# A graph network's counting walk: the one-hot matrices of the last of every eight steps made on GpSimd

### What is the reference?

```python
def _L0_gnn_ref(embeds, qW, kW, vW, rows, cols):
    q = (embeds[rows] @ qW).reshape(e, HEADS, dh)
    k = (embeds[cols] @ kW).reshape(e, HEADS, dh)
    v = (embeds[cols] @ vW).reshape(e, HEADS, dh)
    exp_s = jnp.exp(jnp.clip(jnp.einsum('ehd,ehd->eh', q, k), -10.0, 10.0))
    norms = segment_sum(exp_s, rows)[rows]
    res = segment_sum((exp_s / (norms + 1e-08))[:, :, None] * v, rows)
    return embeds + res

def _gat_layer(x, src, dst, W, a_src, a_dst, b):          # three of them
    h = (x @ W).reshape(N, H, C)
    e = leaky_relu((h * a_src).sum(-1)[src] + (h * a_dst).sum(-1)[dst], 0.2)
    alpha = softmax of e over the edges of each dst
    return segment_sum(h[src] * alpha[:, :, None], dst).reshape(N, H * C) + b

edge_index = jnp.stack([src, dst])
x = _layernorm(x + _L0_gnn_ref(x, L0_gnn_qW, L0_gnn_kW, L0_gnn_vW, src, dst))
x = _layernorm(x + _L1_gnn_ref(x, edge_index, ...))
```

### What was edited?

VectorE's instruction covers seven of the eight steps of a group; GpSimd makes the eighth with four `tensor_scalar` comparisons of 128 columns, behind a small copy of its four values. `hot` and `vals` have the steps as an outer dimension, so that VectorE's seven steps lie in one stretch. TensorE waits for GpSimd ahead of each eighth step. GpSimd starts on a part of `hot` under the same condition as VectorE.

```diff
--- before.py
+++ after.py
@@ -53,6 +53,8 @@
     WB = 16
     WBLOCKS = WALK // WB
     SNAP = WB // 2
+
+    OWN = SNAP - 1
     HC = HEADS * HS + 2 * HEADS
     STEPS = NB // FB * NB
     IDLE = 3
@@ -149,8 +151,10 @@
         with stage() as span:
             w_pad = sb("w_pad", [P, 3, P], F32, span)
 
-            vals = sb("vals", [P, 2 * WBLOCKS, 4, SNAP, 2], BF16, span)
+            vals = sb("vals", [P, 2 * WBLOCKS, SNAP, 4, 2], BF16, span)
             stair = sb("stair", [P, P], BF16, span)
+            mine = sb("mine", [P, 2 * WBLOCKS, 4], F32, span)
+            current = sb("current", [P, 4, 4], F32, span)
             rank_i = sb("rank_i", [P, 640], I32, span)
             rank = sb("rank", [P, 640], F32, span)
             with stage() as part:
@@ -178,7 +182,7 @@
                 g_f = sb("g_f", [P, 4, 4], F32, part)
                 shift_i = sb("shift_i", [P, 7], I32, part)
             with stage() as part:
-                hot = sb("hot", [P, 4, 4, SNAP, P], BF16, part)
+                hot = sb("hot", [P, 4, SNAP, 4, P], BF16, part)
                 held = sb("held", [P, 4, 2, SNAP, P], F32, part)
         with stage() as span:
 
@@ -259,6 +263,9 @@
         s_got = sem("s_got")
         s_prep = sem("s_prep")
         s_hot = sem("s_hot")
+        s_hotp = sem("s_hotp")
+        s_mine = sem("s_mine")
+        s_current = sem("s_current")
         s_step = [sem(f"s_step{i}") for i in range(2)]
         s_snap = [sem(f"s_snap{i}") for i in range(2)]
         s_held = [sem(f"s_held{i}") for i in range(4)]
@@ -375,6 +382,14 @@
                 return 6 + a % 2
             return 8 + ((a >> (low - LANE_LEVELS)) + (a >> (this - LANE_LEVELS))) % 2
 
+        def one_hots(eng, blk, at, half, lo, hi):
+
+            n = (hi - lo) * 4
+            return eng.tensor_tensor(hot[:, at, lo:hi].rearrange("p t r (j two) -> p (t r) j two", two=2),
+                                     stair[:].rearrange("p (j two) -> p j two", two=2).unsqueeze(1).to_broadcast([P, n, P // 2, 2]),
+                                     vals[:, bass.ds(2 * blk + half, 1), lo:hi].rearrange("p b t r two -> p (b t r) two").unsqueeze(2)
+                                     .to_broadcast([P, n, P // 2, 2]), ALU.is_equal)
+
         def both(ap):
             return ap.rearrange("p (h f) -> p h f", h=2)
 
@@ -531,6 +546,22 @@
             pool.sem_inc(s_amax, 1)
             pool.sem_inc(s_pooled, 2)
             pool.sem_inc(s_kept, RING)
+            pool.wait_ge(s_prep, 1)
+            nc.gpsimd.tensor_copy(mine[:], vals[:, :, OWN, :, 0]).then_inc(s_mine, 1)
+            pool.wait_ge(s_mine, 1)
+            with pool.Fori(0, WBLOCKS // 2) as i:
+                for k in range(2):
+                    blk = i * 2 + k
+                    for half in range(2):
+                        for x in range(2):
+                            pool.wait_ge(s_step[x], SNAP * blk + SNAP // 2 * (half + 1) + 1)
+                        nc.gpsimd.tensor_copy(current[:, 2 * k + half, :], one(mine[:, bass.ds(2 * blk + half, 1), :])).then_inc(s_current, 1)
+                        pool.wait_ge(s_current, 2 * blk + half + 1)
+                        stand(pool)
+                        for r in range(4):
+                            last = nc.gpsimd.tensor_scalar(hot[:, 2 * k + half, OWN, r, :], stair[:],
+                                                           current[:, 2 * k + half, r:r + 1], None, ALU.is_equal)
+                        last.then_inc(s_hotp, 1)
 
             with pool.Fori(0, NFC) as c:
                 with pool.Fori(0, NB // RING) as i:
@@ -682,6 +713,8 @@
                     for t in range(WB):
                         if t % SNAP == 0:
                             pe.wait_ge(s_hot, 2 * blk + t // SNAP + 1)
+                        if t % SNAP == OWN:
+                            pe.wait_ge(s_hotp, 2 * blk + t // SNAP + 1)
                         x = t % 2
                         at = 2 * k + t // SNAP
                         back = (at, t % SNAP - 2) if t % SNAP >= 2 else ((at - 1) % 4, t % SNAP - 2 + SNAP)
@@ -689,7 +722,7 @@
                         pe.wait_ge(s_snap[x], SNAP * blk + t // 2 + 1)
                         for kk, tt in (back, (at, t % SNAP)):
                             for h in range(2):
-                                last = nc.tensor.matmul(acc[:, x + t // 2 % 2 * 2, 0:P], hot[:, kk, 2 * h, tt, :], hot[:, kk, 2 * h + 1, tt, :],
+                                last = nc.tensor.matmul(acc[:, x + t // 2 % 2 * 2, 0:P], hot[:, kk, tt, 2 * h, :], hot[:, kk, tt, 2 * h + 1, :],
                                                         start=False, stop=False, skip_group_check=True)
                         last.then_inc(s_step[x], 1)
 
@@ -1229,7 +1262,7 @@
             link(nc.vector.tensor_scalar(got[:], got[:], P - 1, None, ALU.bitwise_and))
             link(nc.vector.scalar_tensor_tensor(pick[:, 0:2, :], at_cell[:].unsqueeze(1).to_broadcast([P, 2, WALK]), -float(P), high[:],
                                                 ALU.mult, ALU.add))
-            by_step = vals[:].rearrange("p b (h s) t two -> p s h b t two", s=2)
+            by_step = vals[:].rearrange("p b t (h s) two -> p s h b t two", s=2)
 
             def twice(ap):
                 return ap.rearrange("p (b t) -> p b t", t=SNAP).unsqueeze(3).to_broadcast([P, 2 * WBLOCKS, SNAP, 2])
@@ -1238,7 +1271,7 @@
                 link(nc.vector.tensor_scalar(by_step[:, 0, h], twice(pick[:, h, :]), -1.0, 200.0, ALU.max, ALU.min))
                 link(nc.vector.tensor_copy(by_step[:, 1, h], twice(got[:, h, :])))
 
-            link(nc.vector.memset(hot[:, 3, :, SNAP - 2:SNAP, :], 0.0))
+            link(nc.vector.memset(hot[:, 3, SNAP - 2:SNAP, :, :], 0.0))
             dve.sem_inc(s_prep, 1)
             with dve.Fori(0, WBLOCKS // 2) as i:
                 for k in range(2):
@@ -1247,11 +1280,7 @@
                         for x in range(2):
 
                             dve.wait_ge(s_step[x], SNAP * blk + SNAP // 2 * (half + 1) + 1)
-                        nc.vector.tensor_tensor(hot[:, 2 * k + half].rearrange("p r t (j two) -> p (r t) j two", two=2),
-                                                stair[:].rearrange("p (j two) -> p j two", two=2).unsqueeze(1)
-                                                .to_broadcast([P, 4 * SNAP, P // 2, 2]),
-                                                vals[:, bass.ds(2 * blk + half, 1)].rearrange("p b r t two -> p (b r t) two").unsqueeze(2)
-                                                .to_broadcast([P, 4 * SNAP, P // 2, 2]), ALU.is_equal).then_inc(s_hot, 1)
+                        one_hots(nc.vector, blk, 2 * k + half, half, 0, OWN).then_inc(s_hot, 1)
 
             dve.wait_ge(s_pe, 2 * len(G4) + 2 * LAYERS)
             link(nc.vector.tensor_tensor(x_sb[:], x_sb[:], x_sb[:], ALU.add))
```

### What did one profiled run look like?

How to read it: one execution, slowest core, us unless ns; L and a number is a source line. 1 busy time by engine, 2 the same in 40 slices (tenths; PEclk the granted TensorE clock), 3 DMA queues, 4 the chain that set the end, 5 groups by cost and what they waited for, 6 DMA issues and landing times.

```text
span 2222.9 us, 46274 instructions
## 1 busy us (share of the span) xinstructions
PE 1635.5 (74%) x16539; PEld 978.7 (44%) x16539; DVE 1983.9 (89%) x1731; ACT 1548.0 (70%) x2148; POOL 604.9 (27%) x294
## 2 busy tenths in 40 slices
PE   3433378888799999999994766776766767766764
PEld 2322248888655555555552422333432334322332
DVE  9787769999799998999898499998699997799997
ACT  1111038888778887888784688886788886888884
POOL 1000000000011111111110166554166553366562
PEclk8655589999999999999997899999999999999998
DMA  1000015655566565666561122220122220222220
GB/s 41 1 0 0 0 70 233 245 235 237 205 119 113 101 111 101 109 106 107 102 112 21 47 78 77 72 75 28 61 77 75 75 73 16 70 78 76 73 78 22
DMA packets 220502, 195.71 MB, mean 88 GB/s; under 512 B 103494, under 2 KB 184518, under 8 KB 220352
## 3 DMA queue, kind: packets, MB, share of 16 engines
q1 hardware_dynamic: 138352, 173.13, 24.0%
q0 software_dynamic: 82000, 20.49, 9.5%
HBM read 104.69 MB, written 88.85 MB: 87 GB/s over the span
## 4 chain that ended last, share of the span: by engine, by line
DVE 56%; PE 20%; issue 19%; ACT 3%; DVEq 1%; DMA 1%; POOL 1%; SPq 0%; ACTq 0%; POOLq 0%
DVE chosen L1459 24%; DVE wts L1290 6%; DVE hot L1250 6%; PE acc L692 6%; DVE key L1162 4%; DVE wts L1285 4%; DVE key L1163 3%; DVE cnt L1279 3%; PE acc L790 3%; PE acc L855 3%; PE acc L618 2%; PE acc L782 1%; PE acc L700 1%; PE acc L844 1%; PE acc L728 1%
## 5 line engine op out<-in xcount | busy, mean ns | idle before, releaser
L1459 DVE SCALAR_TENSOR_TENSOR chosen<-u_row,knee,acc 128x1664 f32<-128x1664 f32 (+1 forms) x450 | 807.7, 1875 | 24.7 <-ACT c_side L1072 20.3
L564 POOL TENSOR_TENSOR chosen<-chosen,c_side 128x1664 f32<-128x1664 f32 (+1 forms) x150 | 486.3, 3242 | 514.2 <-ACT chosen L1079 514.2
L855 PE MATMUL acc<-chosen,h_gain 128*32 128x384 f32 (+1 forms) x4800 | 450.0, 516 | 11.5 <-DVE chosen L1459 9.2
L540 POOL DMA_DIRECT2D counts<-cnt x125 | 109.6, 877 | 1066.8 <-DVE cnt L1279 843.7
L844 PE MATMUL acc<-ident,c 128*128 128x128 bf16 x1875 | 137.4, 227 | 255.3 <-DVE chosen L1459 244.6
L1076 ACT ACTIVATE chosen<-u_row,neg_knee 128x1664 f32<-128x1664 f32 (+1 forms) x150 | 244.4, 1629 | 100.9 <-PE acc L855 100.9
L1250 DVE TENSOR_TENSOR hot<-stair,vals 128x4096 bf16<-128x4096 bf16 x128 | 281.9, 2276 | 0.5 <-DVE hot L1241 0.5
L692 PE MATMUL acc<-hot 128*128 128x128 bf16 x4096 | 252.0, 220 | 31.9 <-DVE hot L1250 31.7
L844 PEld LDWEIGHTS acc<-ident,c 128*128 128x128 bf16 x1875 | 111.3, 101 | 359.1 <-DVE chosen L1459 346.5
L700 PE MATMUL acc<-qk_all 32*128 32x512 f32 x2000 | 249.6, 472 | 7.9 <-ACT wts L986 2.9
L692 PEld LDWEIGHTS acc<-hot 128*128 128x128 bf16 x4096 | 231.0, 98 | 52.9 <-ACT held L977 50.2
(11 more groups left out here) (201 smaller groups left out, 1642.5 us busy)
## 6 DMA issues: line engine op xcount, KB each, us to landing
snaps<-held SPq DMA_DIRECT2D x128, 512.0 KB, 3.2
r_in<-snaps SPq DMA_DIRECT2D x626, 64.0 KB, 2.0
c<-counts SPq DMA_DIRECT2D x75, 416.0 KB, 3.2
c<-counts SPq DMA_DIRECT2D x75, 384.0 KB, 3.1
counts<-cnt POOLq DMA_DIRECT2D x125, 160.0 KB, 3.4
out_dram<-chosen SPq DMA_DIRECT2D x1, 1152.0 KB
edge<-in_src_dram SPq DMA_DIRECT2D x1, 390.6 KB
edge<-in_dst_dram SPq DMA_DIRECT2D x1, 390.6 KB
```

Source lines behind the costliest of these rows:

```text
L564: nc.gpsimd.tensor_tensor(out_w, out_w, c_side[:, n % 2, 0:w], ALU.mult).then_inc(s_pooled, 1)
L855: return nc.tensor.matmul(acc[HS * h:HS * h + HS, q, 0:w], h_gain[:, b, HS * h:HS * h + HS], chosen[:, (n * HEADS + h) % WS, q * w:(q + 1) ...
L1459: nc.vector.scalar_tensor_tensor(chosen[:, (n * HEADS + h) % WS, 0:w], u_row[:, h, GFROM[c] * P:GFROM[c] * P + w], knee[:, b, h:h + 1], ps ...
```

### How long did it take before?

| what | value |
|---|---|
| time, median of 3 runs | 2225.88 us (2224.12 to 2226.4) |
| the profiled execution | 2224.5 us, span 2222.9 us |
| VectorE / TensorE / ScalarE / GpSimd busy | 89% / 74% / 70% / 27% of the span |
| the walk: first and last one-hot instruction start | 310.8 and 590.5 us, 128 of them |
| granted TensorE clock, 310 to 600 us | 0.99 of full speed |

### What happened to the run time?

New time over old: 1.1178, so slower.

The changed kernel takes 2487.23 us (median; 2487.05 to 2487.6) against 2225.24 us for the kernel before in the same runs: slower by 262 us, a ratio of 1.1178 with a 95% interval of 1.1158 to 1.1197.

A forecast was written before the change was run, and what follows sets the result against it. VectorE was taken to pace the walk; holding each other off, its 1.94 us and GpSimd's 1.16 us add to 3.10 us a group against 2.207 us, 114 us more over 128 groups: 2340 us, between 2188 and 2390.

The forecast's parts named there:

- VectorE paces the walk, and gives up an eighth of its work: In the walk VectorE sets the pace; with 3584 of 4096 columns its group falls from 2.207 to 1.94 us.
- The forecast saving of 34 us: In the walk, 128 groups save 0.266 us each if GpSimd works beside VectorE.
- The two engines hold each other off for whole instructions, and the times add: In the walk both engines' SBUF reads exclude each other: 3.10 us a group, 114 us more; slower was given 0.62.
- the row put forward for it: At the kernel's start a VectorE operation on seven columns took 0.89 us and ended as GpSimd's memset ended.
- VectorE is held as well, for whole instructions: In the walk GpSimd's instructions also hold VectorE, which fills its four buffers, stops and lets GpSimd through.
- GpSimd's share is 1.16 us a group: In the walk GpSimd's copy, 0.16 us, and four comparisons at 0.25 us take 1.16 us, within VectorE's 1.94 us.
- The forecast's group of 3.10 us: Eight steps of the walk take VectorE's 1.94 us plus GpSimd's 1.16 us, against 2.207 us before.
- The other side: In the walk both engines read at once, GpSimd hides fully, VectorE's 1.94 us paces: 2192 us; faster had chance 0.36.
- the low end of the range: The forecast's lower bound for the whole kernel, 2188 us, beside the 2192 us if GpSimd hides fully in the walk.

### Why the prediction had the direction right and the size wrong

The forecast was 2340 us, between 2188 and 2390; the changed kernel took 2487 us.

The main cause: in the walk GpSimd's comparisons stand still while VectorE's comparison runs, and GpSimd's own share of a group is by itself longer than the whole group was. A group of eight steps took 2.21 us before and takes 4.30 us in the mean after (from GpSimd's copy for the first group, at 311.1 us, to the one for the last, 127 groups on, at 857.0 us): 2.67 us of GpSimd's own work and about 1.63 us in which a comparison of GpSimd's is held by VectorE's. Of the loss of 262 us some 65 us are GpSimd's own pace, measured with VectorE's comparison replaced by a memset, and the other 200 us the holding.

- **VectorE paces the walk, and gives up an eighth of its work.** Right. With GpSimd's comparisons replaced by memsets of the same place, which leaves the eighth step's matrices out, the kernel took 2190.7 us against 2222.0 us, ratio 0.9858 (0.9837 to 0.9879). The forecast saving of 34 us is there (31 us measured) when nothing else paces the walk.
- **The two engines hold each other off for whole instructions, and the times add.** This was called likelier, not certain, and the row put forward for it is of a different pair of instructions: at the start a VectorE operation on one tensor ended as a GpSimd memset ended. That row does not bear on this pair, as VectorE's comparison was not held beside GpSimd memsets in the walk (2.024 us at most). For GpSimd's comparisons the runs do show the holding. With the row that VectorE compares against moved to PSUM, so that VectorE reads one tensor in SBUF, none of 512 GpSimd comparisons took longer than 0.614 us, and the kernel took 2430.7 us with a VectorE instruction of 3.88 us. With the same row in fp32 in SBUF and VectorE's instruction equally long, one GpSimd comparison in nearly every group took about 4 us, the longest 7.7 us, and the kernel took 2731.9 us, though the two engines then read no tensor in common. The Trainium skill, "SBUF — State Buffer", section "Who interferes with whom", states that a VectorE instruction with two SBUF inputs contends with a GpSimd instruction that reads SBUF, and not with one that only writes; these runs agree, the memsets with their 0.206 us included.
- **VectorE is held as well, for whole instructions.** Hardly, in this pair: VectorE's comparison started 0.21 us into one of GpSimd's and took 2.03 us, against 2.02 us beside GpSimd's memsets. Seven of the 128 started within 0.12 us of the start of a GpSimd comparison, and these took up to 2.20 us. The section just named states that the order of issue decides who blocks; where GpSimd's comparison came first, VectorE lost 0.18 us at most here, though 0.56 us of that comparison were left. So 1.5 to 1.6 us of VectorE's 1.94 us come on top for GpSimd, since the comparison that is under way when VectorE starts still finishes, 0.39 us later in the group from 444 us on.
- **GpSimd's share is 1.16 us a group.** This step failed. It priced a comparison of 128 columns at 0.25 us, although a select of that size, its nearest row, took 0.29 us, and counted the copy as 0.16 us with no wait behind it. A comparison takes 0.58 us, start to start, and the copy 0.38 us with the semaphore behind it: 2.67 us a group, measured alone with VectorE's comparison replaced by a memset (that leaves seven steps' matrices out). The forecast's group of 3.10 us becomes 4.30 us by 1.51 us more for GpSimd and 0.31 us less for the holding; over 128 groups these 1.2 us are 154 us, which is the way from 2340 us to 2487 us within 7 us. The smaller holding took 40 us off what the mis-priced share alone would have cost; that the two errors had opposite signs is luck.
- **The other side: if both read at once, VectorE's 1.94 us paces the walk and the kernel takes 2192 us.** The condition was wrong too. GpSimd's own 2.67 us is longer than the 2.21 us that a group took before, so with VectorE's comparison replaced by a memset, beside which GpSimd kept its own pace, the kernel took 2287.2 us, still 65 us slower than before. At that price of a comparison there was no way to faster, and the low end of the range rested on the same term.
- **The layout** is no part of it: with VectorE making all eight steps in the new layout the ratio was 0.9998 (0.9984 to 1.0012).

### What carries over to other kernels?

Before work goes from VectorE to GpSimd, look at what both read: here nearly every VectorE comparison with two SBUF inputs cost GpSimd's comparisons, which read SBUF too, 1.5 to 1.6 us of its 2.03 us, so the times add instead of overlapping. One input moved to PSUM took that away, with VectorE's instruction at 3.88 us in place of 2.03 us; as the row was in fp32 there, and cost VectorE 3.89 us in SBUF too, a row in bf16 in PSUM might be cheaper, which no run shows. Price GpSimd's share by an instruction of the same kind, with the semaphores between its parts, and compare its sum with the whole period that it is to hide in: 2.67 us against 2.21 us would have decided this change without any contention.

### What did the runs show of the hardware?

- A GpSimd comparison of 128 columns with a scalar from SBUF takes 0.58 us start to start (2.33 us for four of them); four memsets of the same columns take 0.64 us.
- While VectorE's instructions with two SBUF inputs followed one another without a pause, GpSimd got at most one comparison in between two of them, and could miss its turn: in the changed walk's first microseconds, beside four VectorE instructions of 7.98 us in all, its first comparison took 4.00 us and the second 2.10 us.
- A held comparison ended 0.47 us after the VectorE instruction that held it, in the median of the changed walk; one alone takes 0.60 us.
- TensorE's granted clock fell in the changed walk, from 0.99 to 0.79 of full speed, a mean over its two levels (2.4 and 1.2 GHz), with TensorE waiting for GpSimd in 126 of 128 groups. With VectorE's row in PSUM it was 0.99 over the walk, although TensorE waited longer there, 236 us for VectorE against 201 us for GpSimd. What brought it down no run shows. No cost of it shows here, as GpSimd was busy for 381 of 400 us, set the pace and never waited for TensorE.
